# Ten places of one round reordered on all engines of a three-layer decoder kernel

## Chip, cores and metric

The kernel runs on one core of a Trainium2 chip. The metric is the device time of one execution in microseconds; runs of the kernel before lie between 2571.35 and 2572.33 us, with a median of 2571.7 us.

## What is computed

Sixteen independent batch rows of 256 tokens by 2048 features pass three layers, each followed by a layer norm of the sum with its input, all in float32:

```python
# 1: four heads of 512, sigmoid attention; q, k, v are x times sign vectors
scores = einsum('bthd,bshd->bhts', Q, K) * 512 ** -0.5
out = einsum('bhts,bshd->bthd', where(causal, sigmoid(scores * 4.0), 0.0), V)
# 2: linear attention over a context, dim 256, 8 heads of 64
qh = softmax(qh, axis=-2) * 64 ** -0.5; kh = softmax(kh, axis=-1)
context = einsum('bhdn,bhen->bhde', kh, vh)
out = Wo @ einsum('bhde,bhdn->bhen', context, qh) + bo     # normalised per column, times g * 16
# 3: four low-rank experts, top 2 by a router
mid = einsum('tf,erf->ter', flat, A); delta = gates * (mid @ B) * 4
```

## The kernel before

The instructions of each engine are written out by hand in the order in which it runs them. There is no scheduler: `block.tensor` (PE), `block.scalar` (ACT), `block.vector` (DVE), `block.gpsimd` (POOL) and `block.sync` (SP, which issues all DMAs) each have functions `heads(i, ffn)` and `linear(i, nxt)`, and the engines meet only through semaphores. `rounds` (L256) calls `heads(0, False)`, then in a loop `linear(i - 1, i)` and `heads(i, True)` for i = 1 to 15, then `linear(15, None)` and `rest(16)`. One pass of the loop is a round of 156.1 us. It holds the linear phase of batch row i - 1, the third layer of row i - 1 and the attention and key side of row i.

A PSUM bank is given to each product by a fixed table (`bank_of`, L34). PE counts `bank_full` up when a bank is written, and the engine that reads it last counts `bank_free` up; `free(i, stage, n, m)` is PE's wait for the latter. Products in high precision are done as three matmuls (`three`, L352) of high and low parts: ACT copies a result out of its bank as the high part (`..._hi`), and DVE subtracts this from the bank to give the low part (`..._lo`), which frees the bank and lets PE go on. Two buffers of `t_part` take these pairs in turn.

The steps that the change touches:

- Linear phase. PE, at step s: `q_product(s)` (L496, one query tile of 128 tokens by 512, six matmuls of 512 columns), four transposes of normalised queries n = s - 3, twelve matmuls (256 columns) of output product n = s - 4 into bank y, and at each second step from 8 on four transposes of a normalised output (`yt`, q = (s - 8) / 2). The last of these follows `qk(nxt, 0)`, the first scores of the next row. ACT: high part of the turned queries (L773), `q_exps` (L744), `y_squares` (L793), `y_scaled` (L784). DVE: `q_min_sub` (L1249), `q_sums`, `q_factors`, low part (L1312), the guard of the squares' sum (`y_guarded`, L1295), `z_add` (L1326, L1328), `z_stats`. POOL: `q_normed` (L951), the inverse root of the guard (`y_root`, L967).
- Work for the next row in the linear phase, by a table `ahead` of step numbers: `c_split_hi` on ACT and `c_split_lo` on POOL (L914) split a context chunk from buffer `raw`; `xv_make` on POOL; `xd_make` (L1072) on DVE at steps 4 to 7. `x1_split_hi` (ACT, L738) and `x1_split_lo` (POOL, L941) split a chunk of 512 features of the normalised x for the query products.
- Down projection, in the first head: `x2_turned(j)` and `x2_down(j)` on PE (L440, L450), `x2t_hi_parts` (L672) and `x2t_lo_parts` (L1087), j = 0 to 7.
- First mask: `cx_mask(i, 0)` (L1139), which `mt(i, 0, 2)` (L437) multiplies with the output weights.
- Deltas: `delta(k)` (L484) in banks 2 and 3 for k = 0 to 3, added by `ffn_add(k)` (L1237) on DVE.
- Last head: `keys_turned` (L393) transposes a chunk of exponentials, `context` (L402) multiplies it with the context, `g_scale` (L700) reads the sum and frees its bank, `ln_apply` (L1184) normalises x in place.

SP loads in the order of `ahead(i)` (L305). A `raw` buffer is loaded again when POOL's low split has used it (`raw_used`).

## Time and profile before

| | us |
|---|---|
| median of 3 runs | 2571.7 |
| profiled execution | 2573.2 |
| its span, first to last instruction | 2571.5 |
| PE busy in the span | 2423.3 (94%) |
| DVE busy | 1968.2 (77%) |
| ACT busy | 1486.3 (58%) |
| POOL busy | 1019.4 (40%) |
| PE busy in one round of 156.1 | 150.6 |

The mean granted TensorE clock is 0.989 of full speed. Times in the rows below are from the start of the span. A matmul's duration there reaches to the end of its pipeline, so matmuls in a row overlap: their starts are 0.12 us (256 columns) and 0.23 us (512) apart. All rows of the timeline are of one round in the middle; its linear phase begins at 1221.9. Its steps follow each other at some 3.3 us, and a step with transposes of an output at 3.7.

### The profile page before, as it was taken

Reading aid. Unit: us, or ns where it says so; the run is one execution under the profiler, and the core shown is the slowest. Engines: PE = TensorE matmul, PEld = TensorE weight load, DVE = VectorE, ACT = ScalarE, POOL = GpSimd, SP = SyncE. Lnnn points to the kernel's source line nnn. Section 1 sums busy time; section 2 is a strip of 40 time slices with the busy share of each in tenths; the row PEclk is TensorE's granted clock in tenths of the full one; section 3 lists DMA queues with packets and bytes.
Section 4 is the critical chain, followed back from the end, with each engine's and each line's share of the span. In section 5 each row is a group of like instructions: output and inputs, shape, how many; then the busy total and the mean of one; then the engine's idle time right before and its main releaser. Section 6 shows DMA issues by size and latency. Waiting matters only on the chain.

```text
span 2571.5 us, 50331 instructions
## 1 busy us (share of the span) xinstructions
PE 2423.3 (94%) x15300; PEld 2076.0 (81%) x15300; DVE 1968.2 (77%) x4446; ACT 1486.3 (58%) x4754; POOL 1019.4 (40%) x833
## 2 busy tenths in 40 slices
PE   3999999999999999999999999999999999999996
PEld 3887888878888888888878888788888888878785
DVE  6687878778787777878878787787878768778775
ACT  2383754737457374664837547474574746648373
POOL 5162442615426163351624426154261633516241
PEclk8999999999999999999999999999999999999997
DMA  5111121202212111121111212021121111211000
GB/s 199 42 60 40 72 95 67 84 31 77 75 67 91 74 43 58 67 91 75 62 38 74 93 67 86 32 74 75 67 91 74 43 58 67 91 75 64 36 34 34
DMA packets 51404, 176.33 MB, mean 69 GB/s; under 512 B 5024, under 2 KB 5152, under 8 KB 46752
## 3 DMA queue, kind: packets, MB, share of 16 engines
q1 hardware_dynamic: 51104, 172.70, 17.9%
q8 instruction: 143, 2.34, 0.3%
q14 instruction: 157, 1.29, 0.1%
HBM read 139.13 MB, written 33.55 MB: 67 GB/s over the span
## 4 chain that ended last, share of the span: by engine, by line
PE 65%; DVE 15%; ACT 11%; issue 7%; POOL 1%; DMA 0%; ACTq 0%; DVEq 0%; SPq 0%; POOLq 0%
PE bank L354 14%; PE bank L356 13%; PE bank L355 13%; PE bank L365 6%; PE bank L376 6%; PE bank L398 4%; ACT e_buf L753 3%; PE bank L492 2%; PE bank L518 2%; PE bank L548 2%; ACT e_buf L687 1%; DVE e_buf L1262 1%; DVE qmin L1253 1%; DVE xd L1078 1%; DVE t_part L1312 1%
## 5 line engine op out<-in xcount | busy, mean ns | idle before, releaser
L753 ACT ACTIVATE e_buf<-bank,qmin 128x64 f32<-128x64 f32 x1024 | 311.8, 333 | 159.3 <-DVE e_buf L1262 159.3
L354 PE MATMUL bank<-m_part,t_part 128*128 128x256 f32 x1024 | 313.3, 306 | 31.8 <-DVE t_part L1312 31.0
L354 PE MATMUL bank<-ct_part,t_part 128*128 128x256 f32 x1024 | 308.4, 301 | 20.0 <-DVE t_part L1135 19.0
L954 POOL TENSOR_TENSOR e_buf<-e_buf,qrden 128x512 f32<-128x512 f32 x256 | 270.4, 1059 | 127.1 <-DVE qrden L1277 120.0
L355 PE MATMUL bank<-ct_part,t_part 128*128 128x256 f32 x1024 | 289.6, 283 | 0.0
L356 PE MATMUL bank<-ct_part,t_part 128*128 128x256 f32 x1024 | 289.5, 283 | 0.0
L356 PE MATMUL bank<-m_part,t_part 128*128 128x256 f32 x1024 | 289.1, 282 | 0.0
L355 PE MATMUL bank<-m_part,t_part 128*128 128x256 f32 x1024 | 288.8, 282 | 0.0
L1135 DVE TENSOR_TENSOR t_part<-bank,t_part 128x512 fp32r<-128x512 f32 x256 | 172.4, 689 | 117.4 <-ACT t_part L698 115.0
L949 POOL TENSOR_TENSOR rstd<-ve,minus_half 128x2 f32<-128x2 f32 x48 | 33.1, 689 | 576.3 <-DVE ve L1176 576.3
L698 ACT ACTIVATE t_part<-bank 128x512 fp32r<-128x512 f32 x256 | 150.5, 601 | 183.1 <-PE bank L356 161.9
L943 POOL TENSOR_TENSOR c_part<-xa,c_part 128x1024 fp32r<-128x1024 f32 x64 | 152.8, 2388 | 233.7 <-ACT c_part L741 233.7
L939 POOL TENSOR_TENSOR xv<-xa,vb 128x512 f32<-128x512 f32 x128 | 162.6, 1287 | 195.8 <-PE bank L376 186.9
L354 PEld LDWEIGHTS bank<-m_part,t_part 128*128 128x128 f32 x1024 | 194.0, 189 | 53.8 <-DVE t_part L1312 25.2
L927 POOL TENSOR_TENSOR ct_part<-raw,ct_part 128x1024 fp32r<-128x1024 f32 x64 | 153.0, 2390 | 197.9 <-ACT ct_part L669 194.9
L753 ACT ACTIVATION_READ_ACCUMULATOR e_buf<-bank,qmin 128x1 f32 x1024 | 230.2, 226 | 0.0
L354 PE MATMUL bank<-c_part,wk 128*128 128x512 f32 x512 | 215.0, 420 | 10.2 <-POOL c_part L919 10.2
L1253 DVE TENSOR_REDUCE qmin<-bank 128x8 f32<-128x512 f32 x256 | 174.6, 682 | 61.0 <-PE bank L356 60.9
L354 PEld LDWEIGHTS bank<-ct_part,t_part 128*128 128x128 f32 x1024 | 195.2, 191 | 26.1 <-issue 22.8
L354 PE MATMUL bank<-wq,c_part 128*128 128x512 f32 x512 | 212.4, 415 | 0.0
L687 ACT ACTIVATE e_buf<-bank,knmax 128x512 f32<-128x512 f32 x256 | 173.1, 685 | 56.7 <-DVE knmax L1120 56.7
L356 PE MATMUL bank<-wq,c_part 128*128 128x512 f32 x512 | 203.1, 397 | 0.0
(153 smaller groups left out, 7173.1 us busy)
## 6 DMA issues: line engine op xcount, KB each, us to landing
xt_buf<-in_xt SPq DMA_DIRECT2D x64, 512.0 KB, 5.4
raw<-in_ctx SPq DMA_DIRECT2D x64, 512.0 KB, 6.1
xa<-in_x SPq DMA_DIRECT2D x64, 512.0 KB, 4.0
raw<-in_ctxt SPq DMA_DIRECT2D x64, 512.0 KB, 3.6
out<-x SPq DMA_DIRECT2D x32, 1024.0 KB, 4.1
vb<-in_bv_v SPq DMA_DIRECT2D x1, 1024.0 KB, 8.2
x<-in_bt SPq DMA_DIRECT2D x1, 1024.0 KB, 8.9
x<-in_art SPq DMA_DIRECT2D x1, 544.0 KB, 8.6
```

Source lines behind the costliest of these rows:

```text
L354: mm(dst, stat(HI), mov(HI), start=first, stop=False)
L355: mm(dst, stat(HI), mov(LO), start=False, stop=False)
L356: return mm(dst, stat(LO), mov(HI), start=False, stop=last)
L365: last = mm(dst[:, s * T:T + s * P], xt_buf[:, h % 2, dt, s * P:(s + 1) * P], xd[:, h % 2, dt, s * P:T], start=dt == 0 and s == 0, stop=dt ...
L376: last = mm(bank("av", h, t)[:, :], prob[:, h % 2, s + t, :], xv[:, h % 2, s, :], start=s == 0, stop=s == t)
L687: activation(e_buf[:, c * 512:(c + 1) * 512], bank("k", h, c)[:, :], ACT.Exp, bias=knmax[:], scale=-1.0, accum_out=kden4[:, c:c + 1]).then ...
L753: one = activation(e_buf[:, o + h * LD:o + (h + 1) * LD], bank("q", s)[:, h * LD:(h + 1) * LD], ACT.Exp, bias=qmin[:, s % 2, h:h + 1], sca ...
L927: tt(ct_part[:, 4 * c:4 * c + 4, LO, :], raw_slot("ct", c).rearrange("p (k n) -> p k n", k=4), ct_part[:, 4 * c:4 * c + 4, HI, :].bitcast( ...
L939: tt(xv[:, h % 2, t, :], xa[:, t, cols], vb[:, cols], ALU.mult).then_inc(xv_made, 1)
L954: tt(v, v, qrden[:, n % 2, :].unsqueeze(2).to_broadcast([P, LH, LD]), ALU.mult).then_inc(q_norm, 1)
L1135: v.tensor_tensor(t_part[:, c % 2, LO, :], bank("et", h, c)[:, :], t_part[:, c % 2, HI, :].bitcast(F32), ALU.subtract).then_inc(bank_free[ ...
L1253: v.tensor_reduce(qmin[:, s % 2, :], src, AX.X, ALU.min).then_inc(q_min, 1)
```

## The change

The same instructions are issued, and some of them stand elsewhere in their engine's order. In `linear`, the loop over steps ends at step 15 on ACT, POOL and DVE, and what came behind is written out; small helpers (`qt_hi_part`, `y_squares`, `y_scaled`, `y_root`, `qt_lo_part`, `y_guarded`, `z_add`) have the bodies that stood in the loop. The context splits for the next row go to later steps, the splits of x1 chunks 2 and 3 to steps 3 and 4 (ACT) and 3 and 5 (POOL). PE's order changes in the heads alone. The diff, cut to the orders (the bodies of the helpers and the old forms of what they replace are left out):

```diff
@@ -575,9 +575,10 @@
                         x2_turned(i, 6)
                         x2_down(i, 4)
                         x2_turned(i, 7)
+                        x2_down(i, 5)
                     else:
-                        for j in (5, 6, 7):
-                            x2_down(i, j)
+                        x2_down(i, 6)
+                        x2_down(i, 7)
 
                 if ffn:
                     x2_turned(i, 0)
@@ -594,11 +595,13 @@
                 av(i, 1)
                 turned_first(1)
                 if ffn:
-                    delta(i, range(0, 2))
+                    delta(i, [0])
                 qk(i, 2)
                 if ffn:
-                    delta(i, range(2, 4))
+                    delta(i, [1, 2])
                 contexts(i, 1)
+                if ffn:
+                    delta(i, [3])
                 av(i, 2)
                 qk(i, 3)
                 kproj(i, 2, with_mt(1, [(c, lambda k=k: delta(i, [k])) for c, k in zip((1, 2, 3, 3), range(4, 8))]))
@@ -609,8 +612,8 @@
                 context(i, 2, 1, (2, 3))
                 context(i, 2, 2)
                 keys_turned(i, 3, 0)
+                keys_turned(i, 3, 1)
                 context(i, 2, 3)
-                keys_turned(i, 3, 1)
                 context(i, 3, 0, (3, 2))
                 mt(i, 2, 0)
                 if not ffn:
@@ -758,51 +761,66 @@
...
-                ahead = {6: lambda: c_split_hi(nxt, 0),
-                         9: lambda: c_split_hi(nxt, 1), 13: lambda: c_split_hi(nxt, 2),
-                         18: lambda: c_split_hi(nxt, 3)}
-                for s in range(3, NT_ + 5):
...
+                for s in range(3, NT_):
+                    qt_hi_part(i, s - 3)
                     if s == 3:
                         m_hi_part(i, 3)
-                    if s < NT_:
-                        q_exps(i, s)
-                    if s == 5:
-                        x1_split_hi(i, 3)
...
-                    if nxt is not None and s in ahead:
-                        ahead[s]()
+                    q_exps(i, s)
+                    if s < 5:
+                        x1_split_hi(i, s - 1)
+                    if s >= 6 and s % 2 == 0:
+                        y_scaled(i, (s - 6) // 2)
+                    if s >= 5 and s % 2 == 1 and s < NT_ - 1:
+                        y_squares(i, (s - 5) // 2)
+                    if nxt is not None and s in (9, 12):
+                        c_split_hi(nxt, (s - 9) // 3)
+                qt_hi_part(i, 13)
+                y_squares(i, 5)
+                qt_hi_part(i, 14)
+                y_scaled(i, 5)
+                y_squares(i, 6)
+                qt_hi_part(i, 15)
+                y_scaled(i, 6)
+                if nxt is not None:
+                    c_split_hi(nxt, 2)
+                y_squares(i, 7)
+                if nxt is not None:
+                    c_split_hi(nxt, 3)
+                y_scaled(i, 7)
                 if nxt is not None:
                     tanh(nxt, 0)
 
             def heads(i, ffn):
                 if ffn:
-                    x2t_hi_parts(i, 0)
+                    for j in range(3):
+                        x2t_hi_parts(i, j)
                 ct_split_hi(i, 0)
                 if ffn:
-                    for j in range(1, 5):
+                    for j in range(3, 5):
                         x2t_hi_parts(i, j)
                 ct_split_hi(i, 1)
                 if ffn:
@@ -843,9 +861,9 @@
                 if ffn:
                     x3_norm(i)
                 et_hi_parts(i, 2, 2)
-                exp_keys(i, 3, [0])
+                exp_keys(i, 3, [0, 1])
                 et_hi_parts(i, 2, 3)
-                exp_keys(i, 3, [1, 2, 3])
+                exp_keys(i, 3, [2, 3])
                 et_hi_parts(i, 3, 0)
                 x1_split_hi(i, 0)
                 g_scale(i, 2)
@@ -860,7 +878,6 @@
                 m_hi_part(i, 2)
                 gt_copy(i, 3)
                 q_exps(i, 2)
-                x1_split_hi(i, 2)
...
-                ahead = {6: lambda: c_split_lo(nxt, 0, [0]), 7: lambda: c_split_lo(nxt, 0, [1]),
-                         10: lambda: c_split_lo(nxt, 1, [0]), 11: lambda: c_split_lo(nxt, 1, [1]),
-                         13: lambda: c_split_lo(nxt, 2, [0]), 14: lambda: c_split_lo(nxt, 2, [1]),
-                         15: lambda: xv_make(nxt, 0, [0]), 16: lambda: xv_make(nxt, 0, [1]),
-                         20: lambda: c_split_lo(nxt, 3)}
...
-                    if s == 8:
+                ahead = {10: lambda: c_split_lo(nxt, 0, [0]), 11: lambda: c_split_lo(nxt, 0, [1]),
+                         13: lambda: c_split_lo(nxt, 1, [0]), 14: lambda: c_split_lo(nxt, 1, [1]),
+                         15: lambda: xv_make(nxt, 0, [0])}
+                for s in range(3, NT_):
+                    if s >= 6 and s % 2 == 0:
+                        y_root(i, (s - 6) // 2)
+                    q_normed(i, s - 1)
+                    if s == 3:
+                        x1_split_lo(i, 2)
+                    if s == 5:
                         x1_split_lo(i, 3)
-                    if 2 <= s - 1 < NT_:
-                        q_normed(i, s - 1)
                     if nxt is not None and s in ahead:
                         ahead[s]()
+                q_normed(i, NT_ - 1)
+                y_root(i, 5)
+                if nxt is not None:
+                    xv_make(nxt, 0, [1])
+                y_root(i, 6)
+                if nxt is not None:
+                    c_split_lo(nxt, 2)
+                y_root(i, 7)
+                if nxt is not None:
+                    c_split_lo(nxt, 3)
 
...
-                x1_split_lo(i, 2)
...
+                cx_mask(i, 3)
+                q_min_sub(i, 3)
+                m_add(i, 3)
+                qt_lo_part(i, 0)
+                q_sums(i, 2)
+                q_factors(i, 2)
+                m_lo_part(i, 3)
+                for s in range(4, NT_):
...
+                        if s >= 6 and s % 2 == 0:
+                            y_guarded(i, (s - 6) // 2)
+                        q_sums(i, s - 1)
+
+                    q_min_sub(i, s, between)
+                    q_factors(i, s - 1)
+                    qt_lo_part(i, s - 3)
+                    if s == 12:
+                        z_stats(i, 0)
+                    if s >= 9 and s % 2 == 1:
+                        z_add(i, (s - 9) // 2)
...
+                q_sums(i, NT_ - 1)
+                q_factors(i, NT_ - 1)
+                qt_lo_part(i, 13)
+                y_guarded(i, 5)
+                z_add(i, 4)
+                qt_lo_part(i, 14)
+                y_guarded(i, 6)
+                qt_lo_part(i, 15)
+                z_add(i, 5)
+                z_stats(i, 1)
+                y_guarded(i, 7)
+                z_add(i, 6)
+                z_stats(i, 2)
+                z_add(i, 7)
+                if nxt is not None:
+                    probs(nxt, 0)
 
             def heads(i, ffn):
                 if ffn:
                     x2t_lo_parts(i, 0)
                     z_stats(i - 1, 3)
+                    x2t_lo_parts(i, 1)
                     ln_prepare(i - 1, 1)
                 key_min(i, 0, 0)
                 if ffn:
-                    x2t_lo_parts(i, 1)
                     x2t_lo_parts(i, 2)
                 key_min(i, 0, 1)
                 if ffn:
@@ -1371,8 +1410,8 @@
                 probs(i, 1)
                 xd_make(i, 2)
                 key_min(i, 1, 0)
+                cx_mask(i, 0)
                 key_min(i, 1, 1)
-                cx_mask(i, 0)
                 key_min(i, 1, 2)
                 m_add(i, 0)
                 key_min(i, 1, 3)
@@ -1384,16 +1423,17 @@
                 et_lo_parts(i, 1, 1)
                 if ffn:
                     ffn_add(i, 0)
-                    ffn_add(i, 1)
                 key_sum(i, 1)
                 residual_stats(i, 1)
                 probs(i, 2)
                 if ffn:
+                    ffn_add(i, 1)
                     ffn_add(i, 2)
-                    ffn_add(i, 3)
                 et_lo_parts(i, 1, 2)
                 et_lo_parts(i, 1, 3)
                 xd_make(i, 3)
+                if ffn:
+                    ffn_add(i, 3)
                 if ffn:
                     for k in range(4):
                         ffn_stats(i, k)
@@ -1431,15 +1471,19 @@
                 key_min(i, 3, 1)
                 et_lo_parts(i, 2, 2)
                 ln_finish(i, 0)
-                for c in range(CH):
-                    for t in range(CT_):
+                def x1_apply(c, tiles=range(CT_)):
+                    for t in tiles:
                         ln_apply(xa, 0, t, slice(c * 512, (c + 1) * 512))
-                    if c == 0:
-                        et_lo_parts(i, 2, 3)
-                    elif c == 2:
-                        et_lo_parts(i, 3, 0)
+
+                x1_apply(0)
+                et_lo_parts(i, 2, 3)
+                x1_apply(1)
+                x1_apply(2, [0])
+                et_lo_parts(i, 3, 0)
+                x1_apply(2, [1])
+                et_lo_parts(i, 3, 1)
                 key_sum(i, 3)
-                et_lo_parts(i, 3, 1)
+                x1_apply(3)
                 et_lo_parts(i, 3, 2)
                 q_min_sub(i, 0)
                 cx_mask(i, 2)
```

What stands in a row on POOL where the linear phase begins: a loop pass starts at the branch. L943 is `x1_split_lo`, L954 `q_normed`, L967 `y_root`. Before:

```order
L943 TENSOR_TENSOR c_part<-xa,c_part 128x2x512
L265 UNCONDITIONAL_BRANCH
L265 BRANCH_PREFETCH_HINT
L265 ISA
L954 TENSOR_TENSOR e_buf<-e_buf,qrden 128x512
L952 REGISTER_ALU
L954 TENSOR_TENSOR e_buf<-e_buf,qrden 128x512
L952 REGISTER_ALU
L954 TENSOR_TENSOR e_buf<-e_buf,qrden 128x512
L966 ISA
L967 TENSOR_TENSOR yr<-yssm,minus_half 128x2
```

In the changed kernel, L960 is `x1_split_lo`, L971 `q_normed`, L976 `y_root`:

```order
L971 TENSOR_TENSOR e_buf<-e_buf,qrden 128x512
L959 ISA
L960 TENSOR_TENSOR c_part<-xa,c_part 128x2x512
L969 REGISTER_ALU
L971 TENSOR_TENSOR e_buf<-e_buf,qrden 128x512
L969 REGISTER_ALU
L971 TENSOR_TENSOR e_buf<-e_buf,qrden 128x512
L959 REGISTER_ALU
L960 TENSOR_TENSOR c_part<-xa,c_part 128x2x512
L975 ISA
L976 TENSOR_TENSOR yr<-yssm,minus_half 128x2
```

The split of chunk 2 has moved behind the first `q_normed` of the phase, and that of chunk 3 from step 8 to step 5, ahead of the first `y_root`.

On POOL at the end of the linear phase, with L939 `xv_make`, L919 `c_split_lo` and L927 `ct_split_lo`. Before:

```order
L954 TENSOR_TENSOR e_buf<-e_buf,qrden 128x512
L939 TENSOR_TENSOR xv<-xa,vb 128x512
L966 REGISTER_ALU
L967 TENSOR_TENSOR yr<-yssm,minus_half 128x2
L966 REGISTER_ALU
L967 TENSOR_TENSOR yr<-yssm,minus_half 128x2
L916 REGISTER_ALU
L919 TENSOR_TENSOR c_part<-raw,c_part 128x512 x2
```

Now, with L956 `xv_make` and L936 `c_split_lo`:

```order
L956 TENSOR_TENSOR xv<-xa,vb 128x512
L975 REGISTER_ALU
L976 TENSOR_TENSOR yr<-yssm,minus_half 128x2
L933 REGISTER_ALU
L936 TENSOR_TENSOR c_part<-raw,c_part 128x512 x2
L939 REGISTER_ALU
L975 REGISTER_ALU
L976 TENSOR_TENSOR yr<-yssm,minus_half 128x2
L933 REGISTER_ALU
L936 TENSOR_TENSOR c_part<-raw,c_part 128x512 x2
```

The split of context chunk 2 stands between the last two roots now.

On PE behind the second head's first two key turns (L398), where L492 are deltas (two matmuls each) and L365 is `qk`. Before:

```order
L398 MATMUL bank<-ident,e_buf 128x128 x8
L492 MATMUL bank<-b,m_part 128x512 x2
L350 REGISTER_ALU
L492 MATMUL bank<-b,m_part 128x512 x2
L350 REGISTER_ALU
L363 REGISTER_ALU
L365 MATMUL bank<-xd,xt_buf 128x256
```

Now:

```order
L398 MATMUL bank<-ident,e_buf 128x128 x8
L492 MATMUL bank<-b,m_part 128x512 x2
L350 REGISTER_ALU
L363 REGISTER_ALU
L365 MATMUL bank<-xd,xt_buf 128x256
```

One delta stands ahead of the scores instead of two.

## Rows read from the trace of the kernel before

**Rows 1.** The page: busy us (share of the span) and instructions of each engine.

```profile
PE 2423.3 (94%) x15300; PEld 2076.0 (81%) x15300; DVE 1968.2 (77%) x4446; ACT 1486.3 (58%) x4754; POOL 1019.4 (40%) x833
```

**Rows 2.** Waits of PE: who waited for whom, us in total, times, longest.

```profile
PE bank L354 <- DVE t_part L1312: 31.0, 46, 1.0
PE bank L354 <- DVE t_part L1089: 16.5, 33, 0.7
PE bank L398 <- ACT gs L705: 16.2, 16, 1.0
```

**Rows 3.** Timeline: start, us, engine, line, operation, count [idle before, releaser].

```profile
1208.68 0.50 ACT L705 ACTIVATE gs<-bank,krden 128x256 f32<-128x256 f32 x1
...
1209.51 0.63 PE L398 MATMUL bank<-ident,e_buf 128*128 128x128 f32 x4 [1.03 <-ACT gs L705]
...
1227.62 0.36 PE L354 MATMUL bank<-m_part,t_part 128*128 128x256 f32 x1 [0.66 <-DVE t_part L1312]
...
1241.87 0.38 PE L354 MATMUL bank<-m_part,t_part 128*128 128x256 f32 x1 [0.39 <-DVE t_part L1312]
...
1272.15 0.39 PE L354 MATMUL bank<-m_part,t_part 128*128 128x256 f32 x1 [0.99 <-DVE t_part L1312]
...
1281.04 0.66 PE L548 MATMUL bank<-ident,ybuf 128*128 128x128 f32 x4 [0.21 <-DVE x L1328]
...
1287.44 0.34 PE L354 MATMUL bank<-t_part,ar 128*68 128x256 f32 x1 [0.30 <-DVE t_part L1089]
...
1297.14 0.33 PE L354 MATMUL bank<-t_part,ar 128*68 128x256 f32 x1 [0.72 <-DVE t_part L1089]
...
1316.49 0.70 PE L437 MATMUL bank<-wo,cx 128*128 128x256 f32 x2 [0.45 <-DVE cx L1141]
...
1323.25 0.72 PE L492 MATMUL bank<-b,m_part 128*128 128x512 f32 x2 [0.53 <-ACT e_buf L687]
```

**Rows 4.** DVE's line 1078: duration in ns, shortest, median and longest.

```profile
L1078 DVE TENSOR_SCALAR xd<-xt_buf,dcol x256: 340/347/1393, 7.5 to 2425.8; 128x256 f32<-128x256 f32 x128
```

**Rows 5.** Timeline of DVE and POOL at linear step 7.

```profile
1240.61 1.27 POOL L919 TENSOR_TENSOR c_part<-raw,c_part 128x512 fp32r<-128x512 f32 x1 [2.15 <-ACT c_part L664]
...
1241.66 1.43 DVE L1078 TENSOR_SCALAR xd<-xt_buf,dcol 128x256 f32<-128x256 f32 x2
...
1241.84 1.09 POOL L954 TENSOR_TENSOR e_buf<-e_buf,qrden 128x512 f32<-128x512 f32 x1
```

**Rows 6.** Timeline of four engines at the entry of the linear phase.

```profile
1225.10 1.07 ACT L741 ACTIVATE c_part<-xa 128x1024 fp32r<-128x1024 f32 x1
...
1226.24 2.38 POOL L943 TENSOR_TENSOR c_part<-xa,c_part 128x1024 fp32r<-128x1024 f32 x1 [2.64 <-ACT c_part L741]
...
1226.68 0.69 DVE L1312 TENSOR_TENSOR t_part<-bank,t_part 128x512 fp32r<-128x512 f32 x1 [0.28 <-ACT t_part L773]
...
1227.29 1.61 DVE L1152 TENSOR_TENSOR m_part<-ybuf,m_part 128x256 fp32r<-128x256 f32 x1
...
1231.17 0.36 PE L354 MATMUL bank<-m_part,t_part 128*128 128x256 f32 x1
...
1231.73 0.68 DVE L1253 TENSOR_REDUCE qmin<-bank 128x8 f32<-128x512 f32 x1
...
1233.09 0.64 DVE L1312 TENSOR_TENSOR t_part<-bank,t_part 128x512 fp32r<-128x512 f32 x1
...
1234.44 0.36 PE L354 MATMUL bank<-m_part,t_part 128*128 128x256 f32 x1
```

**Rows 7.** Timeline at the tail of the linear phase.

```profile
1270.28 0.70 DVE L1295 TENSOR_SCALAR yssm<-yss 128x2 f32<-128x2 f32 x1 [1.03 <-ACT ybuf L793]
...
1279.75 2.50 POOL L919 TENSOR_TENSOR c_part<-raw,c_part 128x512 fp32r<-128x512 f32 x2
...
1279.82 0.84 ACT L784 ACTIVATE ybuf<-bank,yr 128x256 f32<-128x256 f32 x2 [1.09 <-POOL yr L967]
```

**Rows 8.** The page: DMA issues of one kind, KB each, median us to landing.

```profile
raw<-in_ctxt SPq DMA_DIRECT2D x64, 512.0 KB, 3.6
```

More of the change, by code:

```diff
@@ L759, in q_exps, with qt_hi_part @@
                 activation(rest, rest, ACT.Exp, scale=-1.0).then_inc(q_exp, 1)
[L761 to L773 removed]
+            def qt_hi_part(i, n):
+                act.wait_ge(*full(i, "qt", n))
+                if n >= 2 and n % 2 == 0:
+                    act.wait_ge(y_made, i * (NT_ // 2) + n // 2)
+                elif n >= 2:
+                    act.wait_ge(*full(i, "y", (n - 2) // 2))
+                activation(t_part[:, n % 2, HI, :], bank("qt", n)[:, :], ACT.Copy).then_inc(qt_hi, 1)
@@ new lines, in y_squares, with y_scaled @@
+            def y_squares(i, q):
+                act.wait_ge(*full(i, "y", q))
+                if q >= 2:
+                    act.wait_ge(*full(i, "yt", q - 2))
+                for a in range(2):
+                    activation(ybuf[:, (2 * q + a) % 4, :], bank("y", q)[:, a * T:(a + 1) * T], ACT.Square,
+                               accum_out=yss[:, q % 2, a:a + 1]).then_inc(y_square, 1)
+            def y_scaled(i, q):
+                act.wait_ge(y_r, i * (NT_ // 2) + q + 1)
+                for a in range(2):
+                    last = activation(ybuf[:, (2 * q + a) % 4, :], bank("y", q)[:, a * T:(a + 1) * T],
+                                      ACT.Copy, scale=yr[:, q % 2, a:a + 1])
+                last.then_inc(bank_free[bank_of("y", q)], 1)
@@ L774, in linear @@
+            def linear(i, nxt):
+                for s in range(3, NT_):
+                    qt_hi_part(i, s - 3)
                     if s == 3:
                         m_hi_part(i, 3)
-                    if s < NT_:
-                        q_exps(i, s)
-                    if s == 5:
-                        x1_split_hi(i, 3)
-                    q, a = divmod(s - 6, 2)
-                    if a == 0 and 0 <= q < NT_ // 2:
-                        act.wait_ge(y_r, i * (NT_ // 2) + q + 1)
-                        for a in range(2):
-                            last = activation(ybuf[:, (2 * q + a) % 4, :], bank("y", q)[:, a * T:(a + 1) * T],
-                                              ACT.Copy, scale=yr[:, q % 2, a:a + 1])
-                        last.then_inc(bank_free[bank_of("y", q)], 1)
@@ L787, in linear @@
-                    q, a = divmod(s - 5, 2)
-                    if a == 0 and 0 <= q < NT_ // 2:
-                        act.wait_ge(*full(i, "y", q))
-                        if q >= 2:
-                            act.wait_ge(*full(i, "yt", q - 2))
-                        for a in range(2):
-                            activation(ybuf[:, (2 * q + a) % 4, :], bank("y", q)[:, a * T:(a + 1) * T], ACT.Square,
-                                       accum_out=yss[:, q % 2, a:a + 1]).then_inc(y_square, 1)
```

73 lines of the change are left out of this document (19 added, 54 removed).

## The prediction

> **What bounds the kernel now.** I read the engine shares first: TensorE (PE) is busy 2423.3 us of 2571.5 [rows 1], so only its own idle time, 148.2 us, can be won, and no other engine matters except where PE waits for it. The granted clock's mean is 0.989, so nearly all of the span is at the upper of its two levels (2.4 GHz), and nothing is to be had there. Then I read PE's waits [rows 2]: they come some 15 times, or three or two times that, so in each round. The timeline of one round (its period is 156.1 us) shows where [rows 3]. The reader should see nine waits, none over 1.03 us: for ACT's `g_scale` of head 2 (1209.51), for the low part of the turned queries at PE's linear steps 4 and 8 and in the tail (1227.62, 1241.87, 1272.15), for the last turned output (1281.04), for the low part of x2 in the down projection (1287.44, 1297.14), for the first mask (1316.49) and for a bank of the deltas (1323.25). Where a row says idle 0.66, PE loses 0.15 more, since the next matmul could start before the modelled end of the last one. The change goes at each of these. I walk one round: each instruction starts when its engine has done the one before it and its inputs are there, with durations from the rows.
>
> **A wait that the list of waits does not show.** Some VectorE (DVE) instructions are long without being called waiting. `xd_make`'s median is 0.347 us and its longest 1.393 [rows 4]. In [rows 5] a pair of them starts at 1241.66 while POOL runs from 1240.61 to 1241.88; POOL's next instruction then goes ahead of the second of the pair, and the pair takes 1.43 us. `m_lo_part` takes 1.61 us when it starts beside POOL's `x1_split_lo` of 2.38 us, and the reductions and subtractions that read a PSUM bank beside the same POOL work keep their 0.68 and 0.64 [rows 6]. So a DVE tensor_scalar or two-input operation with all its operands in SBUF stands still until the POOL instruction in progress ends, and if POOL has another ready, the next one stands behind that as well. The Trainium skill, "SBUF — State Buffer", section "SBUF: two separate sides", calls the port pair that the two engines share an exclusive lock held for the whole instruction; if it were a shared bandwidth instead, the loss at the entry below would shrink to little, and the time would be about that of the first rival, 2502 us. The pair of 1.43 us agrees with the lock.
>
> **The change, part by part (us per round).**
>
> First mask: `cx_mask` moves ahead of `key_min(1, 1)`, a reduction of 0.68 like [rows 6]. PE waits 0.45 idle, 0.6 in start times [rows 3]; the mask is ready 0.6 earlier. Gain 0.6, from 0.4 to 0.6. Behind the mask on DVE only the two reductions wait that have the next key chunks as cover.
>
> Deltas: PE does one delta, then the 2.5 us of `qk(2)`, then two more; the bank of delta 1 is freed by an exponential meanwhile. The wait of 0.53 idle, 0.78 in start times [rows 3], goes. Delta 2 now needs `ffn_add(0)`, which is done before `qk(2)` ends. Gain 0.8, from 0.6 to 0.8.
>
> Down projection: product 5 moves ahead of the last key chunk, so `x2t_hi_parts(7)`, which waits for it, runs under that chunk's 1.4 us. The wait before product 7 (0.72 idle, 0.88 in starts) goes; product 5 itself comes 0.25 before its input. The low part of x2 tile 1 moves ahead of `ln_prepare`, which removes the wait before product 1 (0.30 idle, 0.44) [rows 3]. Gain 0.88 + 0.44 - 0.25 = 1.05, from 0.7 to 1.3.
>
> Last head: the key turn of chunk 1 (0.46) goes ahead of the last context chunk, so that chunk ends 0.46 later, and with it the sums that `g_scale` reads. ACT had been late for it by 0.6 (it starts at 1208.68 behind `x1_split_hi(0)`) and is now early enough. PE's wait of 1.03 [rows 3] therefore changes its cover, not much of its end: gain 0.2, from 0 to 0.5. Moving the third normalisation chunk behind `key_sum(3)` frees DVE, but PE is covered by a query product there: nothing.
>
> Entry of the linear phase. PE first wins: without `x1_split_hi(2)` (1.07) ahead of it, ACT copies the first turned queries at 1225.1 instead of 1226.05; `q_sums` and `q_factors` are behind the low part; the low part is ready at 1226.5, PE's first output product starts at 1226.7 instead of 1227.62, and `m_lo_part` does not run beside POOL's split (0.2 more). That is 1.1 won. But the two splits of x1 now fall at steps 3 and 5, where DVE makes `xd` for the next round. DVE's step 4: `x1_split_hi(2)` starts behind `q_exps(3)` at 1227.65 and ends at 1228.7, POOL's split runs 2.4 to 1231.2, and the `q_normed` queued behind it runs 1.1 to 1232.3. DVE comes to its pair at 1229.8, gets the first through at 1231.3 and the second at 1232.4. From there its reduction to the start of the low part is 1.36 (1231.73 to 1233.09), 0.69 for the part and 0.25 to PE's first matmul (1227.62 less the part's end, 1226.68 + 0.69) [rows 3, 6]: 1232.3 + 1.4 + 0.7 + 0.2 = 1234.6. Output product 1 to output product 2, PE's steps 5 and 6, is 3.27 (1231.17 to 1234.44), and product 1 comes at 1230.2 now (0.15 late, ACT's fault), so PE was ready for product 2 at 1233.45: stall 1.16. DVE's step 5: `q_normed(4)` lets the first `xd` through at 1235.05 and `x1_split_lo(3)`, 2.4, goes next: the second ends at 1237.45. Then 1.45 (the reduction, `y_guarded`, and the rest), 0.65 and 0.25: 1239.7 for product 3, for which PE is ready at 1237.9: stall 1.83. If DVE got in ahead of the split here, `y_guarded(0)`, SBUF only as well, would meet it, and 0.4 would be saved at most. From DVE's step 6 on POOL is free of splits: with `c_split_hi(0)` gone from step 6 and `x1_split_hi(3)` from step 5, the old waits before products 3 and 4 (0.13 and 0.53) go. Sum: -1.15 + 0.15 + 1.16 + 1.83 - 0.25 - 0.6 = 1.1 lost, with 0.2 for rounding either way. The bounds: a gain of 1.9 if nothing in SBUF waits for POOL, a loss of 3.5 if one more split of 2.4 falls on the path.
>
> Tail. `qt_hi_part(13)` ahead of the squares removes the wait at 1272.15 (0.99 idle, 1.06 in starts) [rows 3]. What is late next is POOL: `q_normed(15)` and `y_root(5)` stand in a row behind an `xv_make`, and `y_guarded(5)`, which is a tensor_scalar of two columns and took 0.70 beside POOL [rows 7], waits again. I get 0.27 late at output product 14 and 0.3 at product 15, which starts at 1275.3 where it was 1276.1. But `c_split_lo(2)`, a pair of 2.5 as in [rows 7], now stands ahead of `y_root(7)`: from `y_scaled(6)` at 1274.9, 0.7 + 1.1 + 2.5 + 0.7 lead to `y_scaled(7)` at 1280.0 or 0.25 later, where it was 1279.82, and it takes 0.84 [rows 7]. The last turned output, 1281.04 before, starts at 1280.9 to 1281.1: PE's gain of 0.8 is given back whole in a wait of some 1.1 after `qk(0)`. Gain 0.05, from -0.5 to 0.6.
>
> Loads: the raw buffer of ct chunk 0 comes free with `c_split_lo(2)`, at 1279.3 instead of 1268.4, and ACT wants it at 1286.1, since three x2 copies go ahead of it. A ct load lands in 3.6 us (median) [rows 8]: covered, by 3 us. No DMA is added, and SP's queue keeps its order.
>
> **The sum.** Per round 0.6 + 0.8 + 1.05 + 0.2 - 1.1 + 0.05 = 1.6 won; with 0.6 + 0.2 - 1.1 unrounded it is 1.53. Fifteen rounds have all of it: 23. The first heads have mask and last head, 0.8; the last linear phase has no `xd` and no next round, 1.2. Together 25. The profiled execution took 2573.2, 1.5 over the median of the runs; its span of 2571.5 would be 2546.5, and from the median 2571.7 I forecast 2547 us. My own bounds of the terms (entry 0.2 either way, tail, down, last head) make 2530 to 2560.
>
> **The rivals.** (1) DVE's SBUF work does not stand still at the entry: the entry gains 1.9 instead of losing 1.1. 25 + 15 x 3.0 = 70 us: 2502. The lengths in [rows 4 to 6] speak against it, as they are stretched in every round. 0.08. (2) Slower, by one mechanism: the backlog of DVE at the entry is not paid off by PE's step 8, since a third SBUF-only pair (the `xd` of step 6) meets another POOL piece, so that output products 4 and 5 stall as well. It decides once a further 1.55 us per round are lost. One more split-sized block of 2.4 gives -1.53 + 2.4 = 0.9 lost, 13 us: 2585. For it: DVE is the fullest engine after PE in that stretch. Against: POOL holds no split from step 6 to step 9 now. 0.11. (3) Near nothing: the tail's POOL chain is 0.5 worse and the entry 1.0 worse, which leaves 0: 2571. 0.08. (4) The tail keeps its 0.6 because `y_root(7)` is ahead in time: 2538, inside my forecast's range. That the reordering is not carried out can't be, as each engine's program is its order.
>
> **How the numbers follow.** The forecast's case with (4) has 0.73. The range 2530 to 2567 leaves out (1), most of (2) and of (3). It is wider upward than the terms alone, since a hand walk misses waits more often than it invents them. A measurement of this kernel can tell about 0.2% (5 us). Faster by more: 0.73 + 0.08 = 0.81; within: 0.08; slower: 0.11.
>
> **What would show it.** The rows of `cx`, of the deltas and of the down projection lose their waits. `xd_make`'s longest rises from 1.39 to about 2.5 us, and PE waits 1.0 and 1.7 idle for the low part at its steps 6 and 7 in each round; if these are absent, (1) holds. The wait for ACT's `gs` stays near 1 us. The wait at the last turned output grows from 0.2 to about 1 and names ACT's `y_scaled`. If ct chunk 0 shows a wait for its DMA, the load's cover was misjudged. A stall at steps 8 or 9 means (2).

## The result and the profile after

| | us, median (lowest to highest) | ratio to before, 95% interval |
|---|---|---|
| before | 2571.81 (2571.35 to 2572.33) | |
| changed | 2537.39 (2536.63 to 2538.43) | 0.9866 (0.9852 to 0.988) |

The change wins 34.4 us where 25 were forecast. The time is inside the range and 10 us under the predicted 2547. The profiled execution has a span of 2536.7 us. Its page begins as [rows 1] did:

```profile
PE 2397.7 (95%) x15300; PEld 2079.9 (82%) x15300; DVE 1937.9 (76%) x4446; ACT 1493.7 (59%) x4754; POOL 1023.0 (40%) x833
```

PE is now idle for 139.0 us, 9.2 less than before. The rest of the 34.8 us by which the span fell is in PE's busy time (2423.3 before), since the modelled end of a matmul hides part of a wait; starts of the same matmul in successive rounds are therefore the better measure. PE's waits after (columns as in [rows 2]):

```profile
PE bank L354 <- DVE t_part L1313: 38.9, 32, 1.9
PE bank L548 <- ACT ybuf L783: 23.1, 16, 2.3
...
PE bank L398 <- ACT gs L708: 13.2, 16, 0.8
...
PE bank L354 <- DVE t_part L1116: 2.5, 5, 1.1
```

L1313 is L1312 of before (low part of the turned queries), L1116 is L1089 (low part of turned x2), L708 is L705, L783 is L784. The rows for the first mask and for the bank of the deltas are gone, and 16.5 us of x2 waits are 2.5. The low part of the queries is waited for twice per round instead of three times, but longer. The wait for ACT's `y_scaled`, 16 times, is new. PE's timeline of one round, for comparison with [rows 3]:

```profile
1192.94 0.63 PE L398 MATMUL bank<-ident,e_buf 128*128 128x128 f32 x4 [0.84 <-ACT gs L708]
...
1217.91 0.38 PE L354 MATMUL bank<-m_part,t_part 128*128 128x256 f32 x1 [0.93 <-DVE t_part L1313]
...
1222.95 0.39 PE L354 MATMUL bank<-m_part,t_part 128*128 128x256 f32 x1 [1.52 <-DVE t_part L1313]
...
1265.32 0.65 PE L548 MATMUL bank<-ident,ybuf 128*128 128x128 f32 x4 [1.39 <-ACT ybuf L783]
```

Nine waits have become four. Two of them stand at PE's linear steps 6 and 7 (output products 2 and 3), one at the last turned output. What DVE and POOL do ahead of the first two, as in [rows 6]:

```profile
1212.25 2.40 POOL L960 TENSOR_TENSOR c_part<-xa,c_part 128x1024 fp32r<-128x1024 f32 x1 [0.57 <-ACT c_part L744]
1212.69 0.69 DVE L1313 TENSOR_TENSOR t_part<-bank,t_part 128x512 fp32r<-128x512 f32 x1 [0.55 <-ACT t_part L770]
1213.30 2.55 DVE L1105 TENSOR_SCALAR xd<-xt_buf,dcol 128x256 f32<-128x256 f32 x2
1214.61 1.09 POOL L971 TENSOR_TENSOR e_buf<-e_buf,qrden 128x512 f32<-128x512 f32 x1
1215.77 0.68 DVE L1280 TENSOR_REDUCE qmin<-bank 128x8 f32<-128x512 f32 x1
...
1217.70 3.21 DVE L1105 TENSOR_SCALAR xd<-xt_buf,dcol 128x256 f32<-128x256 f32 x2
...
1218.30 2.46 POOL L960 TENSOR_TENSOR c_part<-xa,c_part 128x1024 fp32r<-128x1024 f32 x1
1220.83 0.68 DVE L1280 TENSOR_REDUCE qmin<-bank 128x8 f32<-128x512 f32 x1
```

A pair of `xd_make` (L1105) is worth 0.7 us. The first pair ends just after POOL's split and the `q_normed` queued behind it (1215.7). The second pair begins ahead of the split, but its second half meets it and ends just after it (1220.8). The reduction behind each pair starts at once, and PE's product waits for its chain. The low part at 1212.69 reads a PSUM bank beside the same split and keeps its 0.69. By lines:

```profile
L1105 DVE TENSOR_SCALAR xd<-xt_buf,dcol x256: 339/348/2497, 8.6 to 2390.5; 128x256 f32<-128x256 f32 x128
```

The longest was 1393 ns [rows 4]. The tail (compare [rows 7]; L976 is `y_root`, L936 `c_split_lo`):

```profile
1260.87 2.51 POOL L936 TENSOR_TENSOR c_part<-raw,c_part 128x512 fp32r<-128x512 f32 x2 [1.90 <-ACT c_part L667]
...
1261.95 0.22 DVE L1321 TENSOR_SCALAR yssm<-yss 128x2 f32<-128x2 f32 x1 [0.48 <-ACT ybuf L777]
...
1263.63 0.69 POOL L976 TENSOR_TENSOR yr<-yssm,minus_half 128x2 f32<-128x2 f32 x1 [0.24 <-POOL c_part L936]
...
1264.35 0.84 ACT L783 ACTIVATE ybuf<-bank,yr 128x256 f32<-128x256 f32 x2 [1.58 <-POOL yr L976]
```

`y_guarded(7)` is done at 1262.2, `y_root(7)` starts at 1263.6 behind the split pair, and ACT idles 1.58 us for it.

**Where the time went.** The period of a round, from one mid transpose (L472) to the next, fell from 156.07 to 153.77 us. The same matmuls of one round, compared by their starts, divide the 2.30 (predicted in brackets): first mask +0.60 (0.6), deltas +0.80 (0.8), down projection +1.60 (1.05), last head +0.19 (0.2), entry of the linear phase -0.93 (-1.1), its middle +0.15 (0), tail -0.06 (+0.05). These sum to 2.35, 0.05 of rounding.

### The profile page after: what moved, and what is told of

Same layout as the page of the kernel before. It is cut to its first block, busy times and chain, and to the rows that moved or that the text cites. A ratio compares the mean times of both kernels' runs of the same rounds, so it can differ in the third digit from the quotient of the medians.

```text
span 2536.7 us, 50331 instructions
## 1 busy us (share of the span) xinstructions
PE 2397.7 (95%) x15300; PEld 2079.9 (82%) x15300; DVE 1937.9 (76%) x4446; ACT 1493.7 (59%) x4754; POOL 1023.0 (40%) x833
## 4 chain that ended last, share of the span: by engine, by line
PE 49%; issue 24%; POOL 20%; ACT 3%; DVE 2%; POOLq 1%; DMA 0%; ACTq 0%; SPq 0%; DVEq 0%
PE bank L354 9%; PE bank L356 9%; PE bank L355 9%; POOL e_buf L971 7%; PE bank L376 6%; PE bank L365 5%; POOL c_part L936 5%; POOL yr L976 3%; PE bank L398 3%; POOL c_part L960 3%; PE bank L492 2%; PE bank L446 2%; POOL xv L956 2%; ACT e_buf L690 1%; ACT c_part L744 1%
## 5 line engine op out<-in xcount | busy, mean ns | idle before, releaser
L971 POOL TENSOR_TENSOR e_buf<-e_buf,qrden 128x512 f32<-128x512 f32 x256 | 270.1, 1055 | 255.2 <-DVE qrden L1304 249.6
L354 PE MATMUL bank<-m_part,t_part 128*128 128x256 f32 x1024 | 311.9, 305 | 38.9 <-DVE t_part L1313 38.9
L956 POOL TENSOR_TENSOR xv<-xa,vb 128x512 f32<-128x512 f32 x128 | 162.8, 1290 | 186.6 <-PE bank L376 177.8
L960 POOL TENSOR_TENSOR c_part<-xa,c_part 128x1024 fp32r<-128x1024 f32 x64 | 154.4, 2413 | 197.1 <-ACT c_part L744 197.1
L756 ACT ACTIVATION_READ_ACCUMULATOR e_buf<-bank,qmin 128x1 f32 x1024 | 218.9, 214 | 0.0
```

The lines of the kernel that those rows point to most:

```text
L354: mm(dst, stat(HI), mov(HI), start=first, stop=False)
L756: one = activation(e_buf[:, o + h * LD:o + (h + 1) * LD], bank("q", s)[:, h * LD:(h + 1) * LD], ACT.Exp, bias=qmin[:, s % 2, h:h + 1], sca ...
L956: tt(xv[:, h % 2, t, :], xa[:, t, cols], vb[:, cols], ALU.mult).then_inc(xv_made, 1)
L960: tt(c_part[:, LO, :, c * 512:(c + 1) * 512], xa[:, :, c * 512:(c + 1) * 512], c_part[:, HI, :, c * 512:(c + 1) * 512].bitcast(F32), ALU.s ...
L971: tt(v, v, qrden[:, n % 2, :].unsqueeze(2).to_broadcast([P, LH, LD]), ALU.mult).then_inc(q_norm, 1)
```

## Experiments

Every time below is a median beside runs of the kernel before on the same chip (2572.4 to 2572.9). The period is that of the middle rounds.

| kernel | us | ratio, 95% interval | period |
|---|---|---|---|
| e1: xd later | 2498.4 | 0.9713 (0.9696 to 0.9729) | 151.2 |
| e2: second x1 split later | 2510.4 | 0.9758 (0.9742 to 0.9774) | 152.0 |
| e3: y_root(7) first | 2517.2 | 0.9784 (0.9768 to 0.98) | 152.35 |
| e4: e1 and e3 | 2477.8 | 0.9632 (0.9616 to 0.9649) | 149.76 |
| e5: down projection alone | 2552.1 | 0.9919 (0.9904 to 0.9934) | 154.66 |
| e6: linear phase alone | 2586.4 | 1.0052 (1.0036 to 1.0067) | 156.94 |
| e7: mask and deltas alone | 2552.6 | 0.9922 (0.9907 to 0.9937) | 154.68 |
| e8: last head alone | 2570.0 | 0.9989 (0.998 to 0.9998) | 155.93 |
| e9: xd in another form | 2504.3 | 0.9734 (0.9719 to 0.9749) | 151.67 |
| e10: e4, y_guarded in that form | 2468.9 | 0.9597 (0.9584 to 0.961) | 149.25 |
| e11: e4, a key turn earlier | 2470.7 | 0.9603 (0.959 to 0.9616) | 149.26 |
| e12: e4, e10 and e11 | 2460.5 | 0.9567 (0.9554 to 0.958) | 148.72 |

**Do the two stalls at the entry come from `xd_make` beside POOL's splits?** e1 moves DVE's work away from them and leaves POOL alone; e2 moves one split away and leaves DVE alone.

```diff
-                ahead = {4: lambda: xd_make(nxt, 0, [0]), 5: lambda: xd_make(nxt, 0, [1]),
-                         6: lambda: xd_make(nxt, 1, [0]), 7: lambda: xd_make(nxt, 1, [1])}
+                ahead = {6: lambda: xd_make(nxt, 0, [0]), 7: lambda: xd_make(nxt, 0, [1]),
+                         8: lambda: xd_make(nxt, 1, [0]), 9: lambda: xd_make(nxt, 1, [1])}
```

> The changed kernel with one table edited: the four pairs of xd_make for the next batch row stand at DVE's linear steps 6 to 9 instead of 4 to 7. Nothing else moves; POOL's two x1 splits of 2.4 us stay at its steps 3 and 5. Theory (an SBUF-only operation of DVE stands still behind POOL's instruction, and the pairs at steps 4 and 5 meet the splits): the waits of PE before output products 2 and 3, 1.07 and 1.66 us in starts, go; up to 0.6 stays, since y_guarded(0), SBUF-only too, may still meet the second split. 2.1 to 2.7 us per round over 15 rounds: 31 to 41 us below the changed kernel's 2537, so 2496 to 2506, and xd_make's longest falls to 1.5 us or less. Rival 1 (the stall comes from the x1 splits on ACT and POOL themselves, whatever DVE does there): both waits stay, 2532 to 2540. Rival 2 (DVE is simply too full, and the pairs only count by their 0.35 us each): the pairs now fall on steps that also hold z_add, 2530 to 2545.

```diff
-                    if s == 5:
+                    if s == 8:
                         x1_split_lo(i, 3)
```

> The changed kernel with POOL's x1_split_lo(3) at its linear step 8 instead of 5 (where it stood before the change); ACT's half and DVE's xd_make pairs stay where they are, so the pair of step 5 meets no split while that of step 4 still does. Theory: the wait before output product 3 (1.66 in starts) goes and the one before product 2 (1.07) stays: 1.3 to 1.7 us per round, 20 to 25 us below 2537, so 2512 to 2518. Rival 1 (the stalls come from ACT's x1 splits): both waits stay, 2535 to 2540. Rival 2 (the pair of step 7 or y_guarded(1) meets the moved split of 2.4 and hands the loss on to products 5 or 6): 2530 to 2540 with a new wait there.

e1 took 39.0 us less than the changed kernel, inside the theory's 31 to 41. PE's wait for the low part of the queries, 38.9 us in the changed kernel, and `xd_make` in e1:

```profile
PE bank L354 <- DVE t_part L1313: 4.5, 16, 2.0
```

```profile
L1105 DVE TENSOR_SCALAR xd<-xt_buf,dcol x256: 336/346/1437, 7.5 to 2352.0; 128x256 f32<-128x256 f32 x128
```

e2 took 27.0 us less, 2 more than expected (1.78 per round, of which 1.66 is the stall that it removes), and the first stall stayed at 1.07 in starts:

```profile
PE bank L354 <- DVE t_part L1313: 15.9, 16, 1.9
```

The second stall goes whichever side of the meeting moves, DVE's (e1) or POOL's (e2). The first was undone from DVE's side alone. Both rivals of e1 fall: with the x1 splits on ACT and POOL left in place 0.17 of waiting per round is left here, and DVE isn't too full.

**Does `y_root(7)` behind the split cause the wait at the last turned output?**

```diff
                 y_root(i, 6)
-                if nxt is not None:
-                    c_split_lo(nxt, 2)
                 y_root(i, 7)
                 if nxt is not None:
+                    c_split_lo(nxt, 2)
                     c_split_lo(nxt, 3)
```

> The changed kernel with POOL's y_root(7) ahead of c_split_lo(2) at the tail of the linear phase; ACT and DVE keep their order. Theory (the last turned output waits for y_scaled(7), which waits for y_root(7) behind a split pair of 2.5 us): y_root(7) can start when y_guarded(7) is done, 1.5 us earlier, the wait of 1.39 idle (1.6 in starts) before the last turned output goes, all but 0.1: 1.3 to 1.5 us per round, 20 to 23 us below 2537, so 2514 to 2518. Rival: the splits of context chunks 2 and 3 end 1.8 and 0.9 us later than now, the loads that wait for their raw buffers start as much later, and ACT's first ct copy or the third key chunk waits: part or all of the gain is given back in the down projection, 2525 to 2538.

> Both edits together: xd_make at steps 6 to 9 and y_root(7) ahead of c_split_lo(2). Theory: the two places lie 40 us apart in a round and have nothing in common, so the gains add: 51 to 64 us below the changed kernel's 2537, so 2473 to 2486. Rival (one of the two gains is hidden by the other, or the later xd_make delays qk(0) or the probabilities at the round's seam): the time is that of the better of the two alone, near 2500.

e3 took 20.2 us less than the changed kernel, and the row L548 <- ACT is down from 16 times to the one of the last batch row:

```profile
PE bank L548 <- ACT ybuf L783: 2.3, 1, 2.3
```

The rival of e3 asked whether the loads of ct chunks, which now start later, hold up the down projection. They cost PE next to nothing, but they are no longer covered: ACT's copy of a ct chunk waits for its DMA 19 times in e3, 19.6 us in all. Four of these are in the first 45 us, as in the kernel before. The other 15, of 0.17 to 1.41 us, stand in 13 of the 15 rounds, where the changed kernel has none. Behind the longest PE waits 0.25 for the low part of x2, and behind the others not at all. In e4 the gains add: 39.0 + 20.2 = 59.2 expected, 59.6 measured.

**What is each part of the change worth alone?** The edits are those of the change, one part on the kernel before (e5, e7, e8), or the changed kernel with all other parts put back (e6).

> The kernel before with the down projection's part of the change alone: product 5 ahead of the last key chunk on PE, three copies of turned x2 ahead of the first ct copy on ACT, the low part of x2 tile 1 ahead of ln_prepare on DVE. The prediction had 1.05 us per round for it; the two traces put 1.60 on this stretch. If the part is worth that by itself: 15 x 1.6 = 24, so 2548. If the term of the prediction was right and the rest came from neighbours (the later start after the wait at the last turned output, which lets ACT and DVE catch up): 15 x 1.05 = 16, so 2556.

> The changed kernel with last head, masks, deltas and down projection put back as before: entry and tail of the linear phase alone. By the two traces this part loses 0.93 at the entry and 0.06 at the tail per round and wins 0.15 between, 12.6 us over 15 rounds, and the last linear phase wins 1.4: 11 us above the kernel before, so 2583 (the prediction's own terms, -1.1 + 0.05 with 1.2 at the end, give 2586). Rival: the loss of the linear phase is an effect of its neighbours (a head phase that ends earlier on PE than on ACT and DVE), and by itself the part costs nothing or wins: 2565 to 2573.

> The kernel before with the first mask ahead of key_min(1, 1) and the new order of the first four deltas (and of the additions that free their banks). Theory: the two waits go whole, 0.6 + 0.8 per round with 0.6 in the first heads: 21.6 us below the kernel before, so 2550. Rival: the time won comes back as a longer wait at g_scale of head 2, some 15 us further on, for which ACT sets the time: 2558 or more.

> The kernel before with the last head's part of the change alone: the key turn of chunk 1 ahead of the last context chunk on PE, exp_keys regrouped on ACT, the normalisation of x1 regrouped on DVE. Theory: ACT is now early enough for g_scale, and PE's wait for it only changes its cover: 0.2 per round, 3 us, so 2569. Rival 1 (nothing, the wait moves whole): 2572. Rival 2 (g_scale's wait shrinks by the 0.6 that ACT had been late): 2563.

e6 settles the sign of the linear part: alone it makes the kernel 13.6 us slower, near the 14.6 that the prediction's own terms give and above the 11 read from the two traces. e7 won 20.2 (21.6 expected) and e8 2.8 (3 expected). e5 won 20.8, between the two expectations: 1.41 per round, neither 1.05 nor 1.60. The four periods sum to -1.41 + 0.87 - 1.39 - 0.14 = -2.07, the change gives -2.30, so 0.23 per round come only from the parts together. Most of it stands in one place. In e6, before product 1 of the down projection, PE waits:

```profile
1294.57 0.33 PE L354 MATMUL bank<-t_part,ar 128*68 128x256 f32 x1 [0.51 <-DVE t_part L1112]
```

Before the change the same wait was 0.30 [rows 3]. In starts it is 0.63 for 0.44. The changed linear phase makes this wait longer, and the down projection's part then removes the longer one. Whether the tail or the entry of that phase does it, e6 doesn't tell, as it has both.

**Is it every SBUF-only operation of DVE that stands still, or one form of it?** In the profile of the changed kernel reductions and `bn_stats` that read only SBUF keep their length (`q_sums` 400/410/422 ns), while `xd_make` reaches 2497. So I left `xd_make` where it meets the splits and wrote it in a form that also sums its output.

```diff
-                        last = v.tensor_scalar(xd[:, h % 2, dt, :], xt_buf[:, h % 2, dt, :], dcol[:, col:col + 1],
-                                               None, ALU.mult)
+                        last = v.tensor_scalar(xd[:, h % 2, dt, :], xt_buf[:, h % 2, dt, :], dcol[:, col:col + 1],
+                                               None, ALU.mult, ALU.add, accum_out=unused[:, col:col + 1])
```

> The changed kernel, with xd_make left at DVE's linear steps 4 to 7 where it meets POOL's splits, but each of its multiplications written in the form that also sums its output (the sum goes to a small tile that nobody reads). What xd holds is the same. An SBUF-only reduction of 256 columns takes 0.41 us on DVE in this kernel where this multiplication takes 0.34, so the form costs some 0.1 to 0.25 more each. [...] Theory A (it is the faster two-port form that stands still, not every SBUF-only multiplication): the longest falls from 2.50 to under 0.8 us, PE's waits before output products 2 and 3 go all but some 0.6, 2500 to 2512. Theory B (any tensor_scalar with all its operands in SBUF stands still behind POOL, whatever its form): the longest stays near 2.5, both waits stay and DVE is longer busy: 2537 to 2545.

```profile
L1106 DVE TENSOR_SCALAR_CACHE_REDUCE xd<-xt_buf,dcol x256: 461/474/479, 8.5 to 2359.9; 128x256 f32<-128x256 f32 x128
L1106 DVE DVE_READ_ACCUMULATOR xd<-xt_buf,dcol x256: 75/83/86, 8.9 to 2360.3; 128x1 f32 x128
```

The form takes 0.474 where the other takes 0.348, but never more than 0.479. It isn't spared by coming at another time: 30 of the 256 lie wholly inside one of POOL's x1 splits, and these take 470 to 476 ns. One of them:

```profile
1197.79 2.40 POOL L961 TENSOR_TENSOR c_part<-xa,c_part 128x1024 fp32r<-128x1024 f32 x1 [0.39 <-ACT c_part L745]
...
1198.84 0.47 DVE L1106 TENSOR_SCALAR_CACHE_REDUCE xd<-xt_buf,dcol 128x256 f32<-128x256 f32 x1
```

The kernel is 33.1 us faster than the changed one; theory A holds. The price of the longer form shows elsewhere: in the heads, where `xd_make(2)` stands ahead of the first mask, PE waits for the mask again:

```profile
PE bank L438 <- DVE cx L1169: 6.4, 16, 0.5
```

The Trainium skill, "SBUF — State Buffer", section "Who interferes with whom", says that a DVE instruction contends with GpSimd in a two-port mode, or, with two SBUF inputs, with a GpSimd instruction that reads SBUF, that a reduction doesn't, and that tensor_scalar's form which also writes its accumulator can't enter the two-port modes. The trace agrees on all three: 0.479 longest for this form, 422 ns for `q_sums`, and `m_lo_part` with its two SBUF inputs at 1.61 [rows 6].

e10 takes e4 and gives `y_guarded` (two columns) the same form. In the changed kernel DVE comes to `y_guarded(0)` after the second x1 split; in e4 it comes earlier and meets the split in each round, as here:

```profile
1189.19 2.39 POOL L960 TENSOR_TENSOR c_part<-xa,c_part 128x1024 fp32r<-128x1024 f32 x1
...
1190.40 1.20 DVE L1320 TENSOR_SCALAR yssm<-yss 128x2 f32<-128x2 f32 x1 [0.57 <-ACT ybuf L777]
```

e11 takes e4 and issues a key turn ahead of PE's wait for the bank that `g_scale` frees.

```diff
-                v.tensor_scalar(yssm[:], yss[:, q % 2, :], 1e-24, None, ALU.max).then_inc(y_guard, 1)
+                v.tensor_scalar(yssm[:], yss[:, q % 2, :], 1e-24, None, ALU.max, ALU.add,
+                                accum_out=unused[:, 0:1]).then_inc(y_guard, 1)
```

> The kernel with xd_make at steps 6 to 9 and y_root(7) ahead of c_split_lo(2), and y_guarded (two columns) in the form that also sums its output. In that kernel y_guarded's longest is 1.22 us and PE still waits 0.31 us in starts before output product 3. Theory A (two-port form): the longest falls to 0.3 or less and that wait goes, 0.3 us per round: 2473, where the kernel without this edit took 2477.8. Theory B (any form): it stays at 1.2 and the time is 2478 or slightly above.

```diff
-                context(i, 3, 0, (3, 2))
+                keys_turned(i, 3, 2)
+                context(i, 3, 0)
```

> The kernel with xd_make at steps 6 to 9 and y_root(7) ahead of c_split_lo(2), and on PE in the last head the key turn (3, 2), 0.6 us, issued ahead of PE's wait for the bank that g_scale of head 2 frees, no longer behind it. The wait for ACT's gs (0.84 idle, 1.0 in starts, once a round) is the largest left. Theory: the turn covers half of it, 0.5 to 0.6 us per round, 8 us: 2469 to 2471 against 2477.8. Rival (the turn's bank comes free too late, or the time comes back at the next context chunk, for which ACT copies the turned keys): 2474 to 2478.

```profile
L1321 DVE TENSOR_SCALAR_CACHE_REDUCE yssm<-yss x128: 144/155/157, 141.6 to 2423.3; 128x2 f32<-128x2 f32 x128
```

e10 won 8.9 us where 4.8 were expected: its period is 0.51 shorter, not 0.31. PE is 0.38 ahead from output product 3 on; the other 0.13 comes in the tail, and I didn't trace its cause. e11 won 7.1, near the 8 expected: 0.50 per round. Of its wait of 1.00 in starts 0.26 is left, and 0.50 of the 0.74 shows in the period.

**The best version** has all four.

> The four edits that gave something, in one kernel: xd_make at DVE's steps 6 to 9, y_root(7) ahead of c_split_lo(2), y_guarded in the form that also sums, the key turn (3, 2) ahead of the wait for g_scale's bank. The last two gave 8.9 and 7.1 us on top of the first two (2477.8). Theory: they lie 25 us apart in a round and add: 2461 to 2463. Rival (a head phase that ends 0.5 us earlier on PE only makes the wait at the first output products longer, where DVE or ACT set the time): 2465 to 2469.

It takes 2460.5 us, 4.3% less than the kernel before and 3.0% less than the changed one. 8.9 + 7.1 = 16.0 were to be had over e4, 17.3 came. PE is busy 97%:

```profile
PE 2389.0 (97%) x15300; PEld 2078.0 (85%) x15300; DVE 1873.8 (76%) x4574; ACT 1496.2 (61%) x4754; POOL 1021.6 (42%) x833
```

```profile
PE bank L355 <- DVE t_part L1163: 18.8, 1, 18.8
PE bank L355 <- POOL c_part L938: 9.7, 2, 7.5
...
PE bank L355 <- DVE t_part L1314: 1.2, 2, 0.8
```

No wait that returns in each round is left on the list. The four largest that are stand in the start, and the next two, 3.5 and 2.3 us, behind the loop.

## Why the prediction was right, and where it was not

**Entry: right, in mechanism and nearly in size.** Stalls of 1.16 and 1.83 in starts were walked out before products 2 and 3; they are 1.07 and 1.66. e1, e2 and e9 show the cause, e6 the loss. Rival (1), that DVE's SBUF work doesn't wait for POOL, is refuted by the 2.55 and 3.21 of the pairs; its 2502 is near what the kernel takes once the meetings are gone (2498 in e1, 2504 in e9), in part by chance: it had 45 us for them, on a forecast that was 10 high, and e1 won 39.0.

**"A DVE tensor_scalar or two-input operation with all its operands in SBUF": put too widely.** The tensor_scalar that also sums has all its operands in SBUF and never waits (e9, e10). The forecast didn't hang on it, as `xd_make` and `y_guarded` have the form that does.

**Down projection: the mis-sized term.** It was put at 0.44 + 0.88 - 0.25 = 1.05, with 1.3 as its upper end, and measured 1.60 in the change. Taking 0.25 off was wrong: product 5 starts 0.07 late. And the 0.44 was read from a trace without the changed linear phase, with which it is 0.63 (e6). The two make 0.18 and 0.19 of the 0.55; the remaining 0.18 are gains of some 0.08 at neighbouring products, which I didn't trace to a cause. Over 15 rounds the term missed by 8 us, most of the 10 by which the forecast was high.

**Tail: sum right, by two sizes that were off together.** PE was 1.1 us ahead at output product 15 rather than 0.8, since `y_guarded(5)`, for which the walk had 0.70 again, took 0.17; and it waited 1.6 in starts at the last turned output rather than 1.1. e3 shows the cause that was named.

**Mask, deltas, last head: right**, 0.60, 0.80 and 0.19, and alone 1.39 and 0.14 in e7 and e8. The loads were covered: the one row of the changed kernel that names a DMA of a ct chunk (12.8 us in 3 times, 12.7 in 4 before) is of the first 42 us. By e3 the cover was thinner than it looked, since there ACT waits for these loads.

**Middle of the linear phase: put at nothing, +0.15.** It comes in pieces of 0.03 to 0.07 us between output products 4 and 6, which I didn't trace. The 10 us by which the forecast was high are thus 8 from the down projection, 2 from here and 3 from the entry (0.93 lost where 1.1 was forecast), less 2 in the tail and 1 in the last phase.

**The last linear phase: missed.** It was to win 1.2. The interval from the last mid transpose but one to the last (heads of row 15, its linear phase, the rest) fell by 1.40, and its heads alone account for 1.6. A wait of PE that other rounds don't have at this place stands there:

```profile
2482.39 0.39 PE L354 MATMUL bank<-m_part,t_part 128*128 128x256 f32 x1 [1.95 <-DVE t_part L1313]
```

PE's granted clock falls behind it (columns: stretch, length, PE busy, granted clock, DMA share, GB/s):

```profile
2480.00:2482.39 2.39, 0.45 (x5) 1.00 0.01 3
...
2484.00:2487.00 3.00, 3.00 (x16) 0.50 0.02 5
```

0.50 is the lower of its two levels, 1.2 GHz. DVE isn't late there for want of an input. The high part that it subtracts was ready at 2479.21 and DVE's instruction before had ended at 2479.63, yet the low part starts at 2481.64; the other 255 low parts start within 0.03 us of both. Every run has one such gap of DVE in this phase, whose code stands behind the loop and is run once: 1.5 us in the kernel before, 1.5 to 2.6 in the others, and not always at the same instruction. In e12 it stands between an operation and the read of its own sum, with no wait named (issue):

```profile
2401.60 0.08 DVE L1322 DVE_READ_ACCUMULATOR yssm<-yss 128x1 f32 x1 [2.30 <-issue]
```

Why DVE stands still there, no run shows. The walk had no term for it.

**The other rivals.** No stall stands at steps 8 or 9, so (2) is not there: with the splits of steps 3 and 5 over, DVE catches up within two steps. (3) asked for a tail 0.5 and an entry 1.0 worse. The wait at the last turned output is 0.5 longer than the walk had it, but PE comes to it 0.3 earlier, and the entry is 0.17 better. (4) didn't happen: `y_root(7)` was not ahead in time, and that its 2538 is the time measured is chance.

## What to carry to other kernels

Where GpSimd has long instructions, look at each VectorE tensor_scalar or two-input operation on SBUF that is due beside one: the profile shows the loss as a long instruction (its longest against its median), not as a wait, and two positions in a table of steps were worth 39 us here. Move the operation, or write it in a form that doesn't need both ports. And when a change reorders many places, time its parts alone: here the part with the most edits was the one that lost.

## What the runs showed that I had not expected

- An operation on two columns can cost as much as a large one: `y_guarded` took 1.20 us beside a split, 157 ns at most in its other form, and the edit was worth 8.9 us (e10).
- The order of issue counts inside a pair: of the pair at 1217.70 the first half was issued ahead of the split and took 0.79 us. The second, issued 0.11 behind the split's start, took 2.49.
- Cover can be used up before the time shows it: in e3, and in each kernel with its edit, ACT waits in most rounds for loads that it had waited for at the start alone. PE feels the longest of these waits only: in e12 two, of 1.30 and 1.63 us, make it wait 0.13 and 0.47, and the round with the second is 0.63 longer.
- Waits in neighbouring phases are not independent: the down projection's part was worth 1.41 us per round alone and 1.60 with the other parts.
